# Attention scores with queries and keys exchanged in the stacked layout

## The edit

Queries and keys exchange their layouts. The keys of four heads are one stack (`k_stack`), and the queries have a slot for each head (`q_slots`), zero in the rows of the other heads. In `scores_for_max` the stationary operand is a head's query slot and the moving one the key stack, so each head is a matmul of its own (128 or 256 columns). In `scores_for_exp` the key stack is stationary and the slots of two or four heads move together (512 columns). The rows of the maxima are two for all heads (high and low part) in place of eight, brought in by two DMAs that write one row of 16 slots each, in place of four of eight rows.

```diff
-ROWS_EXP = ROWS_MAX + 2 * HU
+ROWS_EXP = ROWS_MAX + 2
...
-            k_st[p] = sba(f"k_st{p}", [P, H, S], F32R)
-            q_st[p] = sba(f"q_st{p}", [P, U, S], F32R)
+            q_slots[p] = sba(f"q_slots{p}", [P, H, S], F32R)
+            k_stack[p] = sba(f"k_stack{p}", [P, U, S], F32R)
...
             eng.wait_ge(mT_copied, b + 1)
-            for u in range(U):
-                eng.dma_start(q_st[b % NST][ROWS_MAX:ROWS_EXP, u, :].bitcast(F32),
-                              m_rows[2 * HU * u:2 * HU * (u + 1), :].bitcast(F32)).then_inc(m_in[b % NST][u], 16)
+            for c in range(2):
+                eng.dma_start(q_slots[b % NST][ROWS_MAX + c:ROWS_MAX + c + 1, :, :].bitcast(F32),
+                              m_rows[H * c:H * c + H, :].bitcast(F32)).then_inc(m_in[b % NST], 16)
...
-                pe.matmul(bank.rearrange("p (h k) -> p h k", h=heads), q_st[p][0:ROWS_MAX, u, q0:q0 + P], k_st[p][0:ROWS_MAX, first:first + heads, 0:width],
-                          start=part > 0, stop=True, skip_group_check=True).then_inc(s_done, 1)
+                for i in range(heads):
+                    last = pe.matmul(bank[:, width * i:width * i + width], q_slots[p][0:ROWS_MAX, first + i, q0:q0 + P], k_stack[p][0:ROWS_MAX, u, 0:width],
+                                     start=part > 0, stop=True, skip_group_check=True)
+                last.then_inc(s_done, 1)
...
-                pe.wait_ge(m_in[p][u], 16 * (b // NST + 1))
+                if u == 0:
+                    pe.wait_ge(m_in[p], 32 * (b // NST + 1))
                 wait(pe, exp_done, 2 * n - 1)
-                for j in range(HU):
-                    last = pe.matmul(exp_bank0[:, S * j:S * j + S], k_st[p][0:ROWS_EXP, HU * u + j, 0:P], q_st[p][0:ROWS_EXP, u, :])
+                for j in range(0, HU, 2):
+                    last = pe.matmul(exp_bank0[:, S * j:S * j + 2 * S].rearrange("p (h q) -> p h q", h=2), k_stack[p][0:ROWS_EXP, u, 0:P],
+                                     q_slots[p][0:ROWS_EXP, HU * u + j:HU * u + j + 2, :])
                 last.then_inc(st_done, 1)
                 wait(pe, exp_done, 2 * n)
-                for j in range(HU):
-                    last = pe.matmul(exp_bank1[:, P * j:P * j + P], k_st[p][0:ROWS_EXP, HU * u + j, P:S], q_st[p][0:ROWS_EXP, u, P:S])
-                last.then_inc(st_done, 1)
+                pe.matmul(exp_bank1.rearrange("p (h q) -> p h q", h=HU), k_stack[p][0:ROWS_EXP, u, P:S],
+                          q_slots[p][0:ROWS_EXP, HU * u:HU * u + HU, P:S]).then_inc(st_done, 1)
```

More of the change, by code:

```diff
@@ L133, in sba @@
             return attention.enter_context(nc.sbuf_tensor(name, shape, dt))
-        q_st, k_st = [None] * NST, [None] * NST
+        k_stack, q_slots = [None] * NST, [None] * NST
         for p in (2, 0, 1):
-            k_st[p] = sba(f"k_st{p}", [P, H, S], F32R)
-            q_st[p] = sba(f"q_st{p}", [P, U, S], F32R)
+            q_slots[p] = sba(f"q_slots{p}", [P, H, S], F32R)
+            k_stack[p] = sba(f"k_stack{p}", [P, U, S], F32R)
         v_st = [sba(f"v_st{p}", [P, TB, H, 32]) for p in range(2)]
@@ L200, in program @@
         w_rows = nc.dram_tensor("w_rows", [2, E, GW], F32, kind="Internal").ap()
-        const_rows = nc.dram_tensor("const_rows", [HU, 4, U, S], F32, kind="Internal").ap()
+        const_rows = nc.dram_tensor("const_rows", [4, HU, U, S], F32, kind="Internal").ap()
         x_loaded = [sem(f"x_loaded{g}") for g in range(NG)]
@@ L237, in program @@
         mT_copied = sem("mT_copied")
-        m_in = [[sem(f"m_in{p}{u}") for u in range(U)] for p in range(NST)]
+        m_in = [sem(f"m_in{p}") for p in range(NST)]
         st_done = sem("st_done")
@@ L423, in own_slots @@
             def own_slots(p, rows, j):
-                return k_st[p][rows, :, :].rearrange("p (u j) t -> p u j t", u=U)[:, :, j, :].bitcast(F32)
+                return q_slots[p][rows, :, :].rearrange("p (u j) t -> p u j t", u=U)[:, :, j, :].bitcast(F32)
             def const_rows_in(p):
@@ L430, in const_rows_in @@
                 sp.wait_ge(st_zero, p + 1)
+                sp.wait_ge(ones_set, p + 1)
+                sp.dma_start(k_stack[p][ROWS_QK:ROWS_MAX, :, :].bitcast(F32), const_rows[0:2].rearrange("c j u t -> (c j) u t")).then_inc(const_in[p], 16)
                 for j in range(HU):
-                    sp.dma_start(own_slots(p, slice(ROWS_QK + j, ROWS_EXP, HU), j), const_rows[j]).then_inc(const_in[p], 16)
+                    sp.dma_start(own_slots(p, slice(ROWS_QK + j, ROWS_MAX, HU), j), const_rows[2:4, j]).then_inc(const_in[p], 16)
             def rows_to_dram(g, cols, done):
@@ L454, in stacks_in @@
                 tokens = slice(b * S, (b + 1) * S)
-                sp.dma_start(q_st[p][0:ROWS_QK, :, :].bitcast(F32), qk_rows[0:3, :, tokens].rearrange("n (d j u) t -> (n d j) u t", j=HU, u=U)).then_inc(st_in[p], 16)
+                sp.dma_start(k_stack[p][0:ROWS_QK, :, :].bitcast(F32), qk_rows[3:6, :, tokens].rearrange("n (d j u) t -> (n d j) u t", j=HU, u=U)).then_inc(st_in[p], 16)
                 for j in range(HU):
-                    sp.dma_start(own_slots(p, slice(j, ROWS_QK, HU), j), qk_rows[3:6, :, tokens].rearrange("n (d j u) t -> (n d) j u t", j=HU, u=U)[:, j, :, :]
+                    sp.dma_start(own_slots(p, slice(j, ROWS_QK, HU), j), qk_rows[0:3, :, tokens].rearrange("n (d j u) t -> (n d) j u t", j=HU, u=U)[:, j, :, :]
                                  ).then_inc(st_in[p], 16)
@@ L539, in _ @@
             for p in range(NST):
-                pool.memset(q_st[p][ROWS_QK:ROWS_MAX, :, :].bitcast(F32), 1.0).then_inc(ones_set, 1)
+                pool.memset(k_stack[p][ROWS_QK:ROWS_EXP, :, :].bitcast(F32), 1.0).then_inc(ones_set, 1)
             pool.wait_ge(ones_set, NST)
             pool.wait_ge(w_split, 6)
-            pool.memset(k_st[0][:].bitcast(F32), 0.0).then_inc(st_zero, 1)
-            pool.memset(k_st[1][:].bitcast(F32), 0.0).then_inc(st_zero, 1)
+            pool.memset(q_slots[0][:].bitcast(F32), 0.0).then_inc(st_zero, 1)
+            pool.memset(q_slots[1][:].bitcast(F32), 0.0).then_inc(st_zero, 1)
             for p in range(2):
@@ L548, in _ @@
                 pool.memset(v_st[p][:, :, :, HD:HD + 1], 1.0).then_inc(v_const, 1)
-            pool.memset(k_st[2][:].bitcast(F32), 0.0).then_inc(st_zero, 1)
+            pool.memset(q_slots[2][:].bitcast(F32), 0.0).then_inc(st_zero, 1)
             for t in (down_b, part_signs):
@@ L714, in copy_m @@
                 if b:
-                    for u in range(U):
-                        act.wait_ge(m_in[(b - 1) % NST][u], 16 * ((b - 1) // NST + 1))
+                    act.wait_ge(m_in[(b - 1) % NST], 32 * ((b - 1) // NST + 1))
                 act.copy(m_rows[:], mT_bank if b else mT_first).then_inc(mT_copied, 1)
@@ L918, in split_m @@
                 wait(dve, mT_done, b)
-                hi, lo = (m_split[:].rearrange("p t (u c j) -> p t u c j", c=2, j=HU)[:, :, :, c, :] for c in range(2))
-                m = m_neg[:].rearrange("p t (u j) -> p t u j", j=HU)
+                hi, lo = (m_split[:, :, H * c:H * c + H] for c in range(2))
+                m = m_neg[:]
                 dve.tensor_copy(hi, m).then_inc(m_hi, 1)
@@ L1303, in scores_for_max @@
                     if b < NST:
-                        pe.wait_ge(const_in[p], 16 * HU)
+                        pe.wait_ge(const_in[p], 16 * (HU + 1))
                         pe.wait_ge(ones_set, p + 1)
@@ L1620, in constants @@
     hi = (alibi.view(np.uint32) & np.uint32(0xFFFFF000)).view(np.float32)
[L1621 to L1624, removed]
+    rows = np.ones((4, HU, U, S), np.float32)
+    rows[0] = hi.reshape(HU, U, S)
+    rows[1] = (alibi - hi).reshape(HU, U, S)
     before = np.zeros((P, E, E), np.float32)
```

## The program it belongs to

```python
q = (x @ Wq + bq).reshape(b, s, H, HD).transpose(0, 2, 1, 3)
k = (x @ Wk).reshape(b, s, H, HD).transpose(0, 2, 1, 3)
v = (x @ Wv).reshape(b, s, H, HD).transpose(0, 2, 1, 3)
scores = jnp.einsum('bhqd,bhkd->bhqk', q, k) / jnp.sqrt(jnp.float32(HD))
scores = scores - slopes[None, :, None, None] * positions[None, None, None, :]
scores = jnp.where(causal[None, None, :, :], scores, FORESIGHT)
attn = jax.nn.softmax(scores, axis=-1)
out = jnp.einsum('bhqk,bhkd->bhqd', attn, v)
...
x = _layernorm(x + out @ Wo + bo)
```

## Where the time went without the edit

| | before |
|---|---|
| median of three runs | 313.21 us |
| profiled execution, its own time | 312.79 us |
| span in the profile | 311.1 us |
| TensorE matmul busy | 293.2 us (94%) |
| VectorE busy | 235.3 us (76%) |
| ScalarE busy | 149.4 us (48%) |
| GpSimd busy | 168.8 us (54%) |
| from 70 to 115 us: TensorE, VectorE busy | 44.64, 41.29 of 45 us |

### One profiled run, no edit

The page is one execution under the profiler, slowest core; times in us unless marked ns, Lnnn a source line. Parts: engine busy times, 40 slices in busy tenths (PEclk is TensorE's granted clock), DMA queues, the critical chain, the costliest instruction groups (busy, mean ns, idle before and its releaser), DMA issues.

```text
span 311.1 us, 6500 instructions
## 1 busy us (share of the span) xinstructions
PE 293.2 (94%) x2184; PEld 235.8 (76%) x2184; DVE 235.3 (76%) x722; ACT 149.4 (48%) x306; POOL 168.8 (54%) x252
## 2 busy tenths in 40 slices
PE   7999899999999999998899999999999999999990
PEld 3876566676767767676788888988888888888880
DVE  3599887899998999678675395683966849669675
ACT  3633275655757556567333532535326353253513
POOL 4980064765637556652741754617546166387914
PEclk9999999999999999999999999999999999999997
DMA  6765676032322300002341060320602306025102
GB/s 190 243 206 181 231 281 229 27 104 68 108 62 65 92 18 6 5 2 90 117 134 72 2 204 0 101 106 3 204 0 82 124 1 206 1 58 182 34 0 68
DMA packets 27542, 30.38 MB, mean 98 GB/s; under 512 B 3026, under 2 KB 18998, under 8 KB 27510
## 3 DMA queue, kind: packets, MB, share of 16 engines
q1 hardware_dynamic: 27012, 29.75, 29.9%
q10 hardware_dynamic: 498, 0.23, 0.3%
HBM read 22.27 MB, written 7.50 MB: 96 GB/s over the span
## 4 chain that ended last, share of the span: by engine, by line
PE 69%; DVE 16%; issue 8%; POOL 2%; ACT 2%; DMA 1%; ACTq 0%; POOLq 0%; DVEq 0%
PE banks L1389 25%; PE banks L1436 14%; PE banks L1319 6%; DVE banks L912 4%; PE banks L1348 3%; PE banks L1328 3%; PE banks L1332 3%; PE banks L1317 2%; PE banks L1372 2%; PE banks L1288 1%; PE banks L1274 1%; PE banks L1352 1%; POOL silu_w L635 1%; DVE causal_keys L892 1%; DVE m_neg L912 1%
## 5 line engine op out<-in xcount | busy, mean ns | idle before, releaser
L1389 PE MATMUL banks<-f_hi,up_gate 128*128 128x512 f32 x256 | 96.9, 417 | 0.5 <-ACT silu L801 0.5
L635 POOL TENSOR_TENSOR silu_w<-silu,wb_sb 128x512 f32<-128x512 f32 x48 | 62.5, 1317 | 22.2 <-ACT silu L801 15.7
L801 ACT ACTIVATE silu<-banks,gate_b 128x512 f32<-128x512 f32 x64 | 43.7, 685 | 46.7 <-PE banks L1389 37.1
L1108 DVE SCALAR_TENSOR_TENSOR hid_w<-banks,b_cols,silu_w 128x512 f32<-128x512 f32 x48 | 35.7, 746 | 35.3 <-POOL silu_w L635 30.9
L701 ACT ACTIVATE probs<-banks 128x1024 f32<-128x1024 f32 x64 | 48.4, 809 | 29.0 <-PE banks L1328 29.0
L1389 PEld LDWEIGHTS banks<-f_hi,up_gate 128*128 128x128 f32 x256 | 48.3, 189 | 10.7 <-DVE hid_w L1108 1.8
L912 DVE CUSTOM_DVE_ANT_0 banks<-banks,causal_keys 128x256 f32<-128x256 f32 x128 | 51.0, 450 | 4.0 <-PE banks L1319 3.9
L1436 PEld LDWEIGHTS banks<-down_w,hid_w 128*128 128x128 f32 x384 | 50.2, 191 | 3.9
L1436 PE MATMUL banks<-down_w,hid_w 128*128 128x128 f32 x384 | 50.7, 275 | 0.0
L1389 PE MATMUL banks<-f_lo,up_gate 128*128 128x512 f32 x128 | 50.2, 392 | 0.0
L564 POOL TENSOR_TENSOR step<-step 1x1 f32<-1x1 f32 x64 | 11.8, 185 | 58.1 <-ACT probs L701 57.8
(11 more groups left out here) (185 smaller groups left out, 505.9 us busy)
## 6 DMA issues: line engine op xcount, KB each, us to landing
wb_sb<-w_rows SPq DMA_DIRECT2D x48, 256.0 KB, 4.4
q_st<-qk_rows SPq DMA_DIRECT2D x8, 384.0 KB
k_st<-qk_rows SPq DMA_DIRECT2D x32, 96.0 KB
x_sb<-in_L_attn_x_dram SPq DMA_DIRECT2D x4, 256.0 KB, 3.9
qk_rows<-qk_parts SPq DMA_DIRECT2D x2, 512.0 KB, 3.2
qk_rows<-qk_parts SPq DMA_DIRECT2D x1, 1024.0 KB, 4.7
qk_rows<-xb_sb SPq DMA_DIRECT2D x1, 1024.0 KB, 4.7
qk_rows<-x SPq DMA_DIRECT2D x1, 1024.0 KB, 6.4
```

The costliest lines, as they stand in the source:

```text
L635: pool.tensor_tensor(silu_w[e % 2][:], silu[e % 2][:], wb_sb[s % 2][:, e, :], ALU.mult).then_inc(silu_w_done, 1)
L801: act.activation(silu[u % 2][:], gate_bank[u % 2], ACT.Silu, bias=gate_b[:, e:e + 1]).then_inc(silu_done, 1)
L1108: dve.scalar_tensor_tensor(out=dst[:], in0=up_bank[u % 2], scalar=up_b, in1=factor[:], op0=ALU.add, op1=ALU.mult).then_inc(hid_done, 1)
L1389: last = pe.matmul(bank, w, f[s % NF][:], start=(k == 0), stop=(k == 2))
```

## Timing with the edit

The kernel now needs 1.2% more time.

| | before | after |
|---|---|---|
| median | 313.15 us (6 runs, 312.73 to 314.74) | 316.85 us (6 runs, 316.09 to 321.12) |
| ratio, with 95% interval | | 1.0121 [1.0102, 1.0141] |
| profiled execution, its own time; span | 312.79 us; 311.1 us | 316.85 us; 315.1 us |
| TensorE matmul, VectorE busy | 293.2, 235.3 us | 294.0, 235.8 us |
| first matmul of the experts (L1389, L1393) | 143.07 us | 147.10 us |

The kernel became slower by 1.2%. All of it lies in the attention: the experts' first matmul comes 4.03 us later, and the span is 4.0 us longer. TensorE's busy time hardly moved.

What follows compares the result with a forecast made beforehand. TensorE was taken to set the pace in a steady batch, with a period of about 13.2 us. Matmul losses of 1.2 and 0.4 us plus 0.7 for rows, less 0.3, gave +2.0 us: 315.2 us, between 312.2 and 318.6.

Steps and rivals of the forecast that it cites:

- The exchange of small matmuls: TensorE's score matmuls on the chain: about 0.17 us a batch lost, 1.2 us over seven, up to 0.4 more in opening maxima.
- the maxima lose 0.17 us four times a batch: Scores for the maxima: a group's first part, one 0.23 us product, becomes four of 128 columns, 0.40 us.
- the exponential scores win 0.17 us four times: Scores for the exponential: a group's four 128-column products, 0.40 us, become one of 512 columns, 0.23 us.
- one of these wins falls where TensorE waits for VectorE anyway: In VectorE's stretch TensorE has slack, so one of four savings is lost: about 0.17 us a batch.
- 0.4 more at the start: Opening maxima, before the steady batches: the small products lose up to 0.4 us more.
- 0.3 given back at the end: Last batch, which has no maxima: gives back 0.3 us.
- The rows: Before the first exponential scores: both DMAs needed, the second issued 0.63 us later; estimated 0.1 us a batch, 0.7 us.
- The way to the other side: ScalarE and GpSimd finish sooner, TensorE's probability waits shrink, four savings count whole: 312.3 us; no chance of its own given.

## Afterwards

### Why the prediction was right, and which term was too small

The forecast was 315.2 us within 312.2 to 318.6; 316.85 us was measured, 1.2% slower than before. That is inside the range, but the outcome, slower by over 1%, had been given a chance of only 0.30, against 0.66 for a change within 1%: the mechanism was foreseen, and one of its two terms was too small. The main cause of the loss is the rows of the maxima: the first exponential scores of a batch now wait for both DMAs that bring them in, where they waited for the first of four. With two DMAs kept and the first two groups of heads waiting for the first of them alone, the kernel took 314.90 us against 316.86; with four DMAs, each awaited by its own group, it took 314.54. That is 2.0 to 2.3 us of the 3.7.

- The exchange of small matmuls. The forecast said that the maxima lose 0.17 us four times a batch, that the exponential scores win 0.17 us four times, and that one of these wins falls where TensorE waits for VectorE anyway: 1.2 us net, 0.4 more at the start, 0.3 given back at the end, together 1.3 us. With the rows brought in by four DMAs again, so that apart from the shape of the rows only the matmuls differ, the kernel took 314.54 us against 313.22, 1.3 us more. Its trace bears out the terms one by one: against the kernel before, the first transposes of maxima come 0.54 us later, the seven batches between the first and the last transposes take 1.26 us longer (94.30 against 93.04 us), and the stretch from there to the experts' first matmul is 0.28 us shorter. Each side was measured too: with the first part of the maxima as one product in place of four (which leaves out the maxima of three heads of four for half the queries), and four DMAs, the kernel took 310.63 us, so the small products cost 3.9 us and the wide exponential products win 2.6. The forecast had 0.17 x 4 x 7 + 0.4 = 5.2 us for the loss and, with the three wins a batch that count, 0.17 x 3 x 7 + 0.3 = 3.9 us for the gain: both were some 1.3 us too large, and the difference held. These are not two separate checks: both sides are taken from the same kernel of 310.63 us, so whatever holds it back lowers both alike. One reason shows in its chain, where a quicker TensorE meets VectorE's maxima.
- The rows. This is the step that was mis-sized. The forecast saw that the second DMA is issued 0.63 us later and that the first scores need it, and put 0.1 us a batch on it, 0.7 us in all. The measured cost is 2.0 to 2.3 us. The forecast had the same small cost in every batch. The trace of the changed kernel has 2.2 us as the median from issue to landing, but 4.17 us in the first batch and 3.34 us in the seventh, and TensorE stood still for 0.80 us in each. The cost is not an even 0.1 us but two or three waits of 0.3 to 0.8 us, with the start of the batch behind them: the first gap between two transposes of maxima grew from 13.16 to 14.55 us, the seventh from 13.37 to 14.49, and with four DMAs they were 13.53 and 13.47.
- The way to the other side, in which the earlier probabilities shorten TensorE's waits until all four wins count, did not come about: even without the late rows, the period of an ordinary batch was 13.46 us, against 13.25 before.

The two costs hide each other. With the small products alone taken away and both DMAs still awaited, the kernel was hardly faster than the changed one (316.20 and 316.62 us in the better two of four executions, against 316.85), since the matmuls' waits for the rows rose from 1.9 to 3.5 us; with both taken away it was 0.85% faster than before.

Why a transfer of 16 KB sometimes lands 1 to 2 us late shows in the traces, though no run tested it. In the first batch the second DMA is issued as the operands of another batch begin to be loaded (from 35.69 us on), and the 16 DMA engines were busy for about 80% of the 2 us before the rows landed. In the seventh batch they were busy for 10% at most, but a mean over 16 engines hides a single one. From 119 to 120.5 us the profile has one packet on its queue for instructions beside the rows' packets (queue, kind: packets, MB, share of 16 engines):

```profile
q1 hardware_dynamic: 32, 0.02, 5.0%
q8 instruction: 1, 0.02, 3.8%
```

Worked out from that share, the packet held one engine for 0.91 us (0.038 x 16 x 1.5). Of the 16 steps by which the semaphore counts the second DMA, 15 had come by 120.0 us and the last came at 121.17. With the small products alone taken away, the late rows of the seventh and eighth batch have one such packet beside them too.

The lateness is not new, and it is the wait that makes it cost. In the first batch of the kernel before, by the semaphores' steps, the first of the four DMAs had landed 1.9 us after its issue and the other three after 3.2 to 3.6 us, and TensorE waited for none of them. Nor is the first DMA always in time: with the small products alone taken away, both DMAs of the second batch took 3.4 to 3.8 us; from 46 to 52 us the DMA engines were busy for 96% of the time.

### What to carry to other kernels

When transfers are merged, ask which consumer comes first and what it needs: a transfer cut in the order of use, with a semaphore for each part, lets the first consumer start on the first part, and the two more issues on SyncE's queue cost nothing here. Where matmuls exchange their stationary and moving operands, count the small ones on both sides and then ask of each whether it lies on the chain; equal counts need not cancel. And a margin ahead of a DMA should be measured against its slowest landing, not its median: here 4.2 us against 2.2.

### What the runs showed of the hardware

- A product with 128 moving columns and a weight load of its own takes 0.10 us (four in 0.40 us), a quarter of a 512-column product's columns for nearly half of its 0.23 us. The Trainium skill, in "TensorE: Matmul & The Clock Gate", Back-to-back issue gap, says that for pairs of weight load and matmul both set the spacing, about 81 ns for 128 columns; the trace agrees on the kind, and its 100 ns on these float32r products decides on the size.
- The two DMAs of the rows in the kernel after, from SBUF to SBUF, mostly land 2.1 to 2.2 us after their issue, but at times after 3.3 to 4.2 us. The Trainium skill, in "DMA: Bandwidth & Descriptors", Rules for kernel authors, advises to coalesce many small transfers into a large one. Here four of 8 KB, awaited one by one, were 2.3 us better than two of 16 KB awaited together, but two of 16 KB awaited one by one were as good (314.90 against 314.54 us). So these runs decide nothing on the size; the loss came from awaiting the parts together.
- A DMA can land late on account of one engine while the mean over all 16 is low: in the seventh batch 15 of 16 steps had come by 120.0 us and the last came 1.17 us later, with one 16 KB packet of the instruction queue, some 0.91 us long, in that stretch. That the packet was the reason is read from the times alone.
